# Second layer norm of the expert block: transposes by DMA into SBUF, scale and shift on VectorE

### What is the reference?

```python
    q, k, v = ...                      # gated mixtures of 8 projections, 128 wide
    scores = jnp.einsum('bth,bsh->bts', q, k) * scale          # causal
    attn = jnp.einsum('bts,bsh->bth', jax.nn.softmax(scores, axis=-1), v)
    attn_out = jnp.einsum('bth,ehc,bte->btc', attn, o_proj, rw)
    hs = x + attn_out
    n2 = _layernorm(hs, ln2_w, ln2_b)                          # (hs-m)/sqrt(v+eps)*w+b
    rw2 = _gating(n2.reshape(b * t, c), moe_sim, moe_gates, MIN_MOE).reshape(b, t, -1)
    inter = jax.nn.gelu(jnp.einsum('btc,eci->btei', n2, w1), approximate=False)
    moe_out = jnp.einsum('btei,eic,bte->btc', inter, w2, rw2)
    return hs + moe_out
```

### What was edited?

The eight transposes of a tile on TensorE and their PSUM tiles go away. The queue of SyncE issues one DMA transpose per tile from `tmh` into a new SBUF tile `n2r` (two buffers). VectorE then applies weight and bias in eight operations of 128x128, from `n2r` into `act_fm`, one pass after the normalization on ScalarE. The gate products and their eviction move one pass later (tile `it-6`), so the pipeline drains over six passes. The copy of the second half of the transposed softmax (`PT2[:, 1024:]`, tiles 8 to 15) moves from VectorE to ScalarE, behind the exponential. TensorE's waits for all gate logits and residual adds move from ahead of the expert loop to ahead of its first outer products.

```diff
--- before.py
+++ after.py
@@ -218,6 +218,7 @@
     asc = [at("asc%d" % k, [128, D], BF16, WS + 12288 + 2048 * k) for k in range(2)]
     afm = [at("afm%d" % k, [128, D], BF16, WS + 16384 + 2048 * k) for k in range(2)]
     tmh = [at("tmh%d" % k, [128, D], BF16, (WS + 20480, WQ + 12288)[k]) for k in range(2)]
+    n2r = [at("n2r%d" % k, [128, D], BF16, (WQ + 14336, WS + 22528)[k]) for k in range(2)]
     op_b = at("op_b", [128, 8 * 1024], BF16, REG1 + 16384)
     w1b = at("w1b", [128, 2 * 8 * 1024], BF16, REG1)
     w2b = at("w2b", [128, 2 * 8 * 1024], BF16, REG2)
@@ -267,19 +268,10 @@
         ps_pf = ps_sbb[:, 0:256]
         ps_qk = ps_sbb[:, 640:896]
     with ExitStack() as z:
-        with ExitStack() as y:
-            ps_S = ps(y, "ps_S", [128, 2048], F32)
-        with ExitStack() as y:
-            ps_S012 = ps(y, "ps_S012", [128, 1536], F32)
-            ps_n2s = ps(y, "ps_n2s", [128, 1024], BF16)
-        ps_hold = ps(z, "ps_hold", [128, 2048], F32)
+        ps_S = ps(z, "ps_S", [128, 2048], F32)
         ps_T = ps(z, "ps_T", [128, 1024], BF16)
         ps_ag = ps(z, "ps_ag", [128, 512], F32)
-        with ExitStack() as y:
-            ps_om = ps(y, "ps_om", [128, 1024], F32)
-        with ExitStack() as y:
-            ps_om0 = ps(y, "ps_om0", [128, 512], F32)
-            ps_n2m = ps(y, "ps_n2m", [128, 1024], BF16)
+        ps_om = ps(z, "ps_om", [128, 1024], F32)
     with ExitStack() as z:
         ps_i5 = [ps(z, "ps_i5%s" % nm, [128, 1024], F32) for nm in "ab"]
         ps_m5 = [ps(z, "ps_m5%d" % k, [128, 512], F32) for k in range(4)]
@@ -333,8 +325,9 @@
     s_op, s_sp, s_mx, s_ex, s_ptt, s_pte, s_pv, s_asc, s_att, s_ate = [
         sem(n) for n in ("oproj_loaded", "moa_s_psum", "moa_max", "moa_exp", "moa_p_transposed", "moa_pt_ready",
                          "moa_pv_psum", "moa_a_scaled", "moa_a_transposed", "moa_a_ready")]
-    s_om, s_hs, s_m7, s_r7, s_ap7, s_t7, s_e7 = [
-        sem(n) for n in ("oproj_psum", "hs_made", "hs_stats", "hs_rstd", "n2_applied", "n2_transposed", "n2_ready")]
+    s_om, s_hs, s_m7, s_r7, s_ap7, s_e7 = [
+        sem(n) for n in ("oproj_psum", "hs_made", "hs_stats", "hs_rstd", "n2_applied", "n2_ready")]
+    s_nl = [sem("n2_landed%d" % k) for k in range(2)]
     s_mw1 = [sem("moe_w1_loaded%d" % k) for k in range(2)]
     s_mw2 = [sem("moe_w2_loaded%d" % k) for k in range(2)]
     s_mi, s_mg, s_mm, s_mev = [sem(n) for n in ("moe_i_psum", "moe_gelu", "moe_m_psum", "moe_added")]
@@ -431,12 +424,6 @@
 
     def n2a_late(it):
         return it - 4 if 4 <= it < 8 else 5 if it == 8 else -1
-
-    NS = 7
-
-    def n2_psum(i):
-
-        return ps_n2s if i < NS else ps_n2m
 
     def xrow(i):
         return X2[:, i * D:(i + 1) * D]
@@ -972,8 +959,6 @@
                 t.wait_ge(s_hs, i)
                 if i == 0:
                     t.wait_ge(s_op, 64)
-            elif i - 2 >= NS:
-                t.wait_ge(s_e7, i - 1)
             for e in range(8):
                 ins = t.matmul(ps_om[:, half * 512:(half + 1) * 512], afm[i % 2][:, e * 128:(e + 1) * 128],
                                op_b[:, e * 1024 + half * 512:e * 1024 + (half + 1) * 512],
@@ -1003,14 +988,12 @@
 
         t.wait_ge(s_qke, 16)
         t.wait_ge(s_nge, 16)
-        for it in range(NT + 5):
+        for it in range(NT + 6):
             if it < NT:
                 i = it
                 W = 128 * (i + 1)
                 if i > 0:
                     t.wait_ge(s_ex, i)
-                if i == 12:
-                    t.wait_ge(s_e7, NS)
                 for b in range(nblk[i]):
                     w0, w1 = b * 512, min(W, b * 512 + 512)
                     last = b == nblk[i] - 1
@@ -1023,7 +1006,7 @@
                 pt_block(i, 0)
             if 0 <= it - 3 < NT:
                 o_proj(it - 3, 0)
-            i = it - 5
+            i = it - 6
             if 0 <= i < NT:
                 t.wait_ge(s_e7, i + 1)
                 t.wait_ge(s_nge, 16 + i)
@@ -1045,23 +1028,13 @@
             if 0 <= i < NT:
                 t.wait_ge(s_pte, cgrp[i + 1])
                 t.wait_ge(s_asc, i)
-                if i >= 4:
-                    t.wait_ge(s_nge, 16 + i - 3)
+                if i >= 5:
+                    t.wait_ge(s_nge, 16 + i - 4)
                 for j in range(i + 1):
                     ins = t.matmul(ps_ag[:, 0:128], PT2[:, j * 128:(j + 1) * 128], v_tm[:, j * 128:(j + 1) * 128],
                                    start=(j == 0), stop=(j == i))
                 ins.then_inc(s_pv, 1)
-            i = it - 4
-            if 0 <= i < NT:
-                t.wait_ge(s_ap7, i + 1)
-                if i < NS:
-                    t.wait_ge(s_e7, i)
-                else:
-                    t.wait_ge(s_hs, min(it - 2, NT))
-                for c in range(ND):
-                    ins = t.transpose(n2_psum(i)[:, c * 128:(c + 1) * 128], tmh[i % 2][:, c * 128:(c + 1) * 128], idbf[:])
-                ins.then_inc(s_t7, 1)
-            if it > NT:
+            if NT < it < NT + 5:
                 moe_inner_part(0, it - NT - 1)
 
         def moe_outer(n):
@@ -1069,6 +1042,9 @@
             o = (e % 2) * 8192
             if g_ == 0:
                 t.wait_ge(s_mw2[e % 2], 16 * (e // 2 + 1))
+            if n == 0:
+                t.wait_ge(s_hs, 16)
+                t.wait_ge(s_nge, 32)
             t.wait_ge(s_mg, 4 * (n + 1))
             for u in range(4):
                 for half in range(2):
@@ -1082,8 +1058,6 @@
                     ins.then_inc(s_mm, 1)
 
         t.wait_ge(s_e7, 16)
-        t.wait_ge(s_hs, 16)
-        t.wait_ge(s_nge, 32)
         for n in range(1, 32):
             moe_inner(n)
             moe_outer(n - 1)
@@ -1477,22 +1451,29 @@
                 gating_weights(0, d - 1, rw1_tm)
         qk_evict(15)
 
+        def n2_evict(i):
+            v.wait_ge(s_nl[i % 2], 16 * (i // 2 + 1))
+            for c in range(ND):
+                ins = v.tensor_scalar(act_fm[:, c * T + i * 128:c * T + (i + 1) * 128],
+                                      n2r[i % 2][:, c * 128:(c + 1) * 128], lnw_pp[:, 16 + c:17 + c],
+                                      lnw_pp[:, 24 + c:25 + c], ALU.mult, ALU.add)
+            ins.then_inc(s_e7, 1)
+
         v.wait_ge(s_x3st, 256)
         for it in range(NT + 6):
             if it < NT:
                 v.wait_ge(s_sp, it + 1)
                 v.reduce_max(smx[:, it:it + 1], ps_S[:, 0:128 * (it + 1)], AX.X, negate=True).then_inc(s_mx, 1)
+            if 0 <= it - 5 < NT:
+                n2_evict(it - 5)
             i = it - 1
             if 0 <= i < NT:
                 v.wait_ge(s_ex, i + 1)
-                if ngrp[i] == 2:
-                    v.wait_ge(s_ptt, cgrp[i] + 2)
-                    v.tensor_copy(PT2[:, 1024:128 * (i + 1)], ps_T[:, 0:128 * (i - 7)]).then_inc(s_pte, 1)
                 ch.link(v.reciprocal(rrec[:, i:i + 1], rsum[:, i:i + 1]))
                 p = 15 - i
                 ch.link(v.tensor_scalar(rwr[:, (i % 2) * 8:(i % 2) * 8 + 8], rw1_tm[:, p * 8:p * 8 + 8],
                                         rrec[:, i:i + 1], None, ALU.mult))
-            i = it - 5
+            i = it - 6
             if 0 <= i < NT:
                 gate_evict(16 + i, ps_ag[:, 128:264], i)
             i = it - 3
@@ -1812,7 +1793,7 @@
             if 0 <= i < NT:
                 s.wait_ge(s_r7, i + 1)
                 if i >= 2:
-                    s.wait_ge(s_t7, i - 1)
+                    s.wait_ge(s_nl[i % 2], 16 * (i // 2))
                 s.activation(tmh[i % 2][:], xrow(i), AF.Identity, bias=nmH[:, i:i + 1],
                              scale=rH[:, i:i + 1]).then_inc(s_ap7, 1)
             if it < NT:
@@ -1821,20 +1802,16 @@
                     s.wait_ge(s_ptt, cgrp[it - 1])
                 s.activation(P2[it % 2][:, 0:128 * (it + 1)], ps_S[:, 0:128 * (it + 1)], AF.Exp, bias=smx[:, it:it + 1],
                              accum_out=rsum[:, it:it + 1]).then_inc(s_ex, 1)
+            i = it - 1
+            if 0 <= i < NT and ngrp[i] == 2:
+                s.wait_ge(s_ptt, cgrp[i] + 2)
+                s.activation(PT2[:, 1024:128 * (i + 1)], ps_T[:, 0:128 * (i - 7)], AF.Identity).then_inc(s_pte, 1)
             i = it - 2
             if 0 <= i < NT:
                 s.wait_ge(s_att, i + 1)
                 if i >= 2:
                     s.wait_ge(s_om, 2 * (i - 1))
                 s.activation(afm[i % 2][:], ps_T[:], AF.Identity).then_inc(s_ate, 1)
-            i = it - 4
-            if 0 <= i < NT:
-                s.wait_ge(s_t7, i + 1)
-                for c in range(ND):
-                    ins = s.activation(act_fm[:, c * T + i * 128:c * T + (i + 1) * 128],
-                                       n2_psum(i)[:, c * 128:(c + 1) * 128], AF.Identity,
-                                       bias=lnw_pp[:, 24 + c:25 + c], scale=lnw_pp[:, 16 + c:17 + c])
-                ins.then_inc(s_e7, 1)
             if it > NT:
                 moe_gelu(0, it - NT - 1)
         gate_exp(1, 0)
@@ -2105,7 +2082,7 @@
```

(8 more changed lines are left out.)

### What does the profiler show before the change?

The page is one execution under the profiler, slowest core; times in us unless marked ns, Lnnn a source line. Parts: engine busy times, 40 slices in busy tenths (PEclk is TensorE's granted clock), DMA queues, the critical chain, the costliest instruction groups (busy, mean ns, idle before and its releaser), DMA issues.

```text
span 2175.7 us, 32985 instructions; the slowest of 8 cores (2163.9 to 2175.7 us)
## 1 busy us (share of the span) xinstructions
PE 2021.1 (93%) x11268; PEld 1003.5 (46%) x11268; DVE 1088.9 (50%) x1811; ACT 726.1 (33%) x1111; POOL 318.9 (15%) x723
## 2 busy tenths in 40 slices
PE   4998898999999995799988889999999999999996
PEld 2554444444444442566655544444444444444442
DVE  4466868666666647677757832222222222222256
ACT  3675764122222253455428851111111111111122
POOL 3201424000000036433311110000000000000023
PEclk9999999999999997799999999999999999999998
DMA  9877777844445369200134031304040403030134
GB/s 221 187 186 214 229 233 169 152 117 115 110 106 123 77 107 164 54 31 31 40 57 71 2 59 26 72 1 77 1 78 1 75 4 68 10 61 17 39 114 157
DMA packets 176613, 198.83 MB, mean 91 GB/s; under 512 B 116892, under 2 KB 122052, under 8 KB 176452
## 3 DMA queue, kind: packets, MB, share of 16 engines
q1 hardware_dynamic: 119204, 130.06, 21.8%
q0 software_dynamic: 57248, 66.67, 18.0%
HBM read 199.88 MB, written 25.17 MB: 103 GB/s over the span
## 4 chain that ended last, share of the span: by engine, by line
PE 80%; DVE 7%; issue 4%; ACT 3%; DMA 3%; POOL 2%; DVEq 0%; SPq 0%; POOLq 0%; ACTq 0%
PE ps_m L1079 19%; PE ps_i5a L994 10%; PE ps_i5b L994 10%; PE ps_y L735 9%; PE ps_h L710 9%; PE ps_pj L760 6%; PE ps_qkv L537 3%; PE ps_qkv L489 2%; PE ps_o L639 2%; PE ps_s L615 2%; DMA wv_b<-L_attn_W_qkv 2%; PE ps_qkv L519 1%; DVE bst L1098 1%; ACT q_fm L1834 1%; PE ps_om L978 1%
## 5 line engine op out<-in xcount | busy, mean ns | idle before, releaser
L1536 DVE SCALAR_TENSOR_TENSOR X<-ps_m,rw_tm,X 128x512 f32<-128x512 f32 x256 | 192.2, 751 | 629.6 <-PE ps_m L1079 626.7
L1079 PE MATMUL ps_m<-w2b,hm 128*128 128x512 bf16 x2048 | 447.7, 379 | 2.3 <-DVE X L1536 2.3
L1079 PEld LDWEIGHTS ps_m<-w2b,hm 128*128 128x128 bf16 x2048 | 200.0, 98 | 244.9 <-issue 4.7
L735 PE MATMUL ps_y<-w2c,hf 128*128 128x512 bf16 x1024 | 234.4, 387 | 18.8 <-DVE X L1311 14.4
L1802 ACT ACTIVATE hm<-ps_i5a 128x1024 bf16<-128x1024 f32 x64 | 65.5, 1023 | 534.3 <-PE ps_i5a L994 534.3
L994 PE MATMUL ps_i5a<-q_fm,w1b 128*128 128x512 bf16 x1024 | 231.5, 379 | 1.8 <-ACT hm L1802 1.8
L994 PE MATMUL ps_i5b<-q_fm,w1b 128*128 128x512 bf16 x1024 | 231.5, 379 | 0.0
L710 PE MATMUL ps_h<-q_fm,w1c 128*128 128x512 bf16 x1024 | 227.9, 379 | 0.0
L1311 DVE TENSOR_TENSOR X<-X,ps_y 128x512 f32<-128x512 f32 x224 | 152.8, 687 | 111.5 <-PE ps_y L735 111.2
L1695 ACT ACTIVATE hf<-ps_h,b_pp 128x512 bf16<-128x512 f32 x128 | 86.9, 686 | 316.9 <-PE ps_h L710 316.9
L760 PE MATMUL ps_pj<-wqkv,n1b 128*128 128x384 bf16 x1024 | 183.5, 328 | 7.7 <-DVE v_tm L1338 5.1
(11 more groups left out here) (322 smaller groups left out, 2296.2 us busy)
## 6 DMA issues: line engine op xcount, KB each, us to landing
tw<-L_ffn_W SPq DMA_DIRECT2D x64, 512.0 KB, 4.6
wabs<-L_ffn_W SPq DMA_DIRECT2D x48, 512.0 KB, 6.1
w1b<-L_ffn_w POOLq DMA_DIRECT2D x8, 2048.0 KB, 15.1
w2b<-L_ffn_w POOLq DMA_DIRECT2D x8, 2048.0 KB, 14.3
xs<-L_attn_x SPq DMA_DIRECT2D x8, 1024.0 KB, 11.7
wearly<-L_ffn_W SPq DMA_DIRECT2D x16, 512.0 KB, 8.4
xin<-L_attn_x POOLq DMA_DIRECT2D x16, 512.0 KB, 9.3
x_sc<-xin POOLq DMA_DIRECT2D x16, 512.0 KB, 5.6
```

Of the source, the lines that this page charges most:

```text
L735: ins = t.matmul(ps_y[k % 3][:], hf[n % 2][:, ic * 512 + u * 128:ic * 512 + (u + 1) * 128], w2c[c % 2][:, ic * 1024 + half * 512:ic * 1024 ...
L1079: ins = t.matmul(ps_m5[k % 4][:], hm[n % 2][:, ic * 512 + u * 128:ic * 512 + (u + 1) * 128], w2b[:, o + ic * 1024 + half * 512:o + ic * 10 ...
L1536: v.scalar_tensor_tensor(dd, ps_m5[k % 4][:], rw2_tm[:, i * 8 + e:i * 8 + e + 1], dd, ALU.mult, ALU.add).then_inc(s_mev, 1)
```

### What were the times without the change?

| | before |
|---|---|
| time, median of 3 | 2179.04 us (2179.04 to 2179.09) |
| profiled execution: its own time | 2177.52 us |
| span of its slowest core (the page) | 2175.7 us |
| spans of the 8 cores | 2163.9 to 2175.7 us |
| TensorE busy | 2021.1 us (93%) |
| VectorE busy | 1088.9 us (50%) |
| ScalarE busy | 726.1 us (33%) |
| GpSimd busy | 318.9 us (15%) |

### Faster or slower?

The kernel now needs 0.88% more time.

| | before | after |
|---|---|---|
| time, median of 7 | 2179.88 us | 2199.42 us |
| ratio to before | 1 | 1.0088, 95% interval 1.0077 to 1.0099 |
| span of the slowest core | 2175.7 us | 2197.9 us |
| TensorE, VectorE, ScalarE busy | 2021.1, 1088.9, 726.1 us | 2022.9, 1113.9, 687.4 us |

What follows compares the result with a forecast made beforehand. ScalarE and engine alternation bound the pipeline before, VectorE after: plus 4 us, plus 1 to 2 in passes ahead, plus 1 to 2 for the moved copy, minus 5 to 6 in the drain; about plus 2, 2181 us, between 2171 and 2191.

Steps and rivals of the forecast that it cites:

- no difference: Whole kernel: time within 0.2% of before, chance 0.42, against 0.25 for faster and 0.33 for slower.
- The DMA transposes have a whole pass and stay hidden: Attention pipeline: each DMA transpose has a whole pass to land, so no time was added for it.
- VectorE becomes the bound: Filled pipeline: VectorE goes from 56.07 to 64.4 of 66 us, 70 with gaps; plus 4 us there.
- 1.5 us per tile: VectorE's eight scale-and-shift operations from SBUF, estimated at 0.17 to 0.20 us each.
- The softmax copy behind the exponential costs plus 1 to 2: Softmax copy moved to ScalarE: V products and scaling wait longer, plus 1 to 2 us.
- The drain returns 5 to 6 us: Pipeline drain: returns to TensorE's pace, about 32 us for 38, minus 5 to 6.
- one way to the other side: VectorE's SBUF operations overlap down to 0.1 us each and fit a pass: 2171 us; faster by over 0.2%, chance 0.25.

### Why was the prediction wrong?

The prediction was 2181 us, within 2171 to 2191, with "no difference" as the likeliest case; the median is 2199.42 us. The main cause of the loss has two halves. The stage that the change touches, from the first row maximum to the first outer product of the experts, grew by 18.7 us on core 3. Of these, 8.8 us lie ahead of tile 6 and are the first DMA transpose, which ran beside a 2 MB load of expert weights (w2b) and landed after 13.1 us instead of 3.1. Another 11.2 us are the passes of tiles 6 to 15, made longer by VectorE's eight operations per tile and by the softmax copy behind the exponential. In the drain 1.2 us came back.

1. **"The DMA transposes have a whole pass and stay hidden": wrong, and the largest miss.** The prediction put their wait at nothing and showed no row for it. The other DMA transposes of the kernel before are quick, against a pass of 7 to 9 us (target and source, count, median us to landing):

```profile
w2c<-wtb SPq DMA_TRANSPOSE x64, 3.2
w1c<-wtb SPq DMA_TRANSPOSE x32, 4.2
```

   But the first new transpose, issued at 1155.2 us on the slowest core, came while the loads of w1b and w2b were under way. Their issues (start, duration) and their landings (size, us from issue to landing):

```profile
1133.86 0.89 POOL L2070 DMA_DIRECT2D w1b<-L_ffn_w  x1 [4.73 <-PE ps_pj L747]
1134.74 0.88 POOL L2074 DMA_DIRECT2D w2b<-L_ffn_w  x1
...
w1b<-L_ffn_w POOLq DMA_DIRECT2D x1, 2048.0 KB, 22.6
w2b<-L_ffn_w POOLq DMA_DIRECT2D x1, 2048.0 KB, 33.9
```

   So w1b landed at about 1156.5 us and w2b at 1168.6; the transpose landed 13.9 us after its issue, at 1169.1. On all eight cores it landed 12.9 to 13.9 us after its issue and about 0.5 us behind w2b. Until then VectorE stood still for 10.6 us, and TensorE, whose projection waits for the residual add behind it in VectorE's order, for 10.0. With w2b's load moved behind the stage, all 16 transposes of core 3 landed within 3.2 us and the stretch up to tile 6 took 28.3 us instead of 38.8, less than the 30.0 of the kernel before. The trace of before had the warning, in the share that the DMA engines were busy (0.79, then 0.01):

```profile
core 6: us, PE busy (x) PEld busy (x) DVE busy (x) ACT busy (x) POOL busy (x), PEclk, DMA share, GB/s
1127.00:1176.00 49.00, 39.15 (x312) 22.33 (x311) 31.46 (x64) 27.97 (x56) 6.66 (x16) 0.93 0.79 129
1176.00:1242.00 66.00, 59.30 (x613) 38.36 (x611) 56.07 (x97) 60.89 (x107) 7.97 (x24) 1.00 0.01 2
```

   How the transpose was slowed can be seen on core 3: it was issued at 1157.1 us, and its queue moved nothing before 1161. From 1160 to 1168 us 651 packets of the first two transposes moved beside 657 of the load, and the other 1461 in the 3 us after, when the load had ended. The Trainium skill, DMA: Bandwidth & Descriptors, section Queues, rings and completion order, says that each DMA engine serves the queues with work in turn, one packet at a time. The trace agrees once the transposes' packets flow, with about as many of theirs as of the load's; the 4 us ahead of them, most of which are the issue itself (3.9 us, where the others took 1.2), stay unexplained.

2. **"VectorE becomes the bound": right. "1.5 us per tile": too small.** The scale and shift took 1.86 us per tile, 29.8 in 16 tiles. With one copy of 0.42 us in its place, three passes from tile 6 took 21.9 us instead of 25.0, the same as before the change. So 3.1 us there belong to the eight operations alone. The prediction's estimate went down from 0.26 us for the same operation out of PSUM to 0.17 to 0.20 out of SBUF; back to back it took 0.23. At 128 columns most of that is what each instruction costs on top: a multiplication over 2048 columns takes 0.75 us in the kernel before, so eight operations of 128 columns took 2.5 times as long as one over twice as many columns in all. The Trainium skill, VectorE: DVE Perf Modes, section The TRN2 errata, says that operations that read SBUF pay a fixed extra per instruction, so that many small ones pay it many times. The traces agree in kind: 1.86 us for eight operations, 0.42 for one copy of the same data, though a copy is not a scale and shift.

3. **"The softmax copy behind the exponential costs plus 1 to 2": right in mechanism, wrong as a sum.** The prediction added this cost to that of VectorE's load as if they were separate terms. From tile 9 to 15 the stage took 48.7 us before and 56.8 after. With the softmax copy put back alone it took 56.1, with the eight operations made one copy alone 56.2, with both 46.7. Each of the two fills the pass by itself: VectorE by its work, 51.51 of 56 us busy with the softmax copy back; ScalarE's copy by the chain exponential, copy, transposes, V products, scaling, in which TensorE waited up to 2.8 us a pass. In this part the change adds 8.1 us. The sum had about 4 for VectorE over all filled passes and 1 to 2 for the copy.

4. **"The drain returns 5 to 6 us": mostly not.** From the last row maximum to the first outer product of the experts it fell by 1.2 us on core 3. The last gate column came 2.8 us sooner after that maximum (42.3 us for 45.1), and 1.6 us were lost behind it. TensorE went idle for 5.3 us on the gelu, which stands behind the gate's exponential in ScalarE's order, and ran the next 16 products slower: 5.30 us for 3.61 on core 3, 1.7 more, which is all that was lost there. On the slowest core, after the change:

```profile
1302.91 3.62 PE L979 MATMUL ps_i5b<-q_fm,w1b 128*128 128x512 bf16 x16
...
1311.80 6.21 PE L979 MATMUL ps_i5a<-q_fm,w1b 128*128 128x512 bf16 x16 [5.28 <-ACT hm L1783]
```

   The same 16 products take 3.62 us ahead of the pause and 6.21 behind it, in part at the half clock. In the kernel before, TensorE's wait at this place was 1.8 us, and the products kept their pace:

```profile
1286.77 3.62 PE L994 MATMUL ps_i5b<-q_fm,w1b 128*128 128x512 bf16 x16
1292.21 3.61 PE L994 MATMUL ps_i5a<-q_fm,w1b 128*128 128x512 bf16 x16 [1.83 <-ACT hm L1802]
```

   With the softmax copy put back and the eight operations made one copy, the drain fell by 4.4 us (59.4 for 63.8), near what was predicted; with either edit alone it stayed at 62.0 and 63.9. So the same two costs that fill the passes took most of this gain too.

5. **Not in the sum at all: TensorE's clock.** In the filled passes the granted clock fell from 1.00 to 0.94, part of each longer pass. It fell after TensorE had stood idle for one to three microseconds per pass, and it was 0.99 again in the kernel in which both causes of those waits were gone. What it cost by itself in the passes wasn't separated from the waits.

The prediction named one way to the other side: with cheap operations on VectorE the time would be 2171 us. Cheap operations alone didn't do it. With one copy of 0.42 us in place of the eight operations the time was 1.006 of before, and with the softmax copy put back as well 1.0008, no difference beyond its interval (0.9981 to 1.0036). Only with the load of w2b late too was it faster, 0.9951 of before (0.9907 to 0.9995), all with weight and bias left out. Behind tile 6, where the first transpose no longer counts, the kernel with copy and softmax copy but without the late load took 127.8 us for 134.4 of before: that is what TensorE's lost transposes and waits were worth, 6.6 us on core 3. Whether the late load would help the kernel before by itself was not run.

### What carries over to other kernels?

A transpose moved from TensorE to DMA takes its length from what else the DMA engines do at that moment: look for the stretch in which the first one falls, and at what is being loaded there, not at the median of others. When a change puts work on two engines that alternate within a pass, the costs don't add; each can fill the pass alone, so undoing one shows nothing, and only undoing both shows either. Work split into operations of 128 columns is costed by instruction, not by column.

### What did the runs show of the hardware?

- An SBUF to SBUF DMA transpose of 128x1024 bf16 lands in 3.1 us with the DMA engines otherwise idle, and in 12.9 to 13.9 us when it is issued some 13 us before a 2 MB load lands; it then lands about 0.5 us behind that load.
- VectorE takes 1.86 us for eight scale-and-shift operations of 128x128 bf16 in SBUF, 0.23 each back to back, and 0.42 us for one copy of 128x1024 bf16.
- After a pause of 5.3 us, TensorE took 5.30 and 6.21 us (two cores) for 16 products that take 3.62 at the full clock; after a pause of 1.8 us it took 3.61.
- On ScalarE the softmax copies of tiles 8 to 15 took 5.1 us where VectorE took 3.7.
